# One product for rope and values, and a reordered opening, in the projection stage of a causal attention kernel

**Trace summary.** How to read it: one execution, slowest core, us unless ns; L and a number is a source line. 1 busy time by engine, 2 the same in 40 slices (tenths; PEclk the granted TensorE clock), 3 DMA queues, 4 the chain that set the end, 5 groups by cost and what they waited for, 6 DMA issues and landing times. The chain is left out here.

```text
span 423.1 us, 7853 instructions
## 1 busy us (share of the span) xinstructions
PE 379.0 (90%) x2554; PEld 173.4 (41%) x2554; DVE 348.1 (82%) x727; ACT 324.7 (77%) x388; POOL 150.3 (36%) x180
## 2 busy tenths in 40 slices
PE   3997999999999999999999999979698989999980
PEld 2763332322332322332322333223246668787750
DVE  5898888889988899988889988898956997959442
ACT  2367999999899999899999998967645555655550
POOL 4159114234311233510232500136276723627220
PEclk9997999999999999999999999989988999999995
DMA  5157396964610211410111200000000000000000
GB/s 156 32 157 215 99 307 169 294 213 120 181 37 3 60 48 37 112 37 0 44 59 47 74 2 0 2 0 2 2 2 0 2 0 2 25 0 25 2 25 25
DMA packets 18965, 27.67 MB, mean 65 GB/s; under 512 B 4436, under 2 KB 10196, under 8 KB 18932
## 3 DMA queue, kind: packets, MB, share of 16 engines
q0 software_dynamic: 7472, 15.48, 13.2%
q1 hardware_dynamic: 11468, 11.88, 9.7%
HBM read 20.00 MB, written 7.34 MB: 65 GB/s over the span
## 5 line engine op out<-in xcount | busy, mean ns | idle before, releaser
L623 ACT ACTIVATE p_sb<-ps 128x1024 f32<-128x1024 f32 x272 | 252.9, 1097 | 18.8 <-PE ps L1047 18.6
L1068 PE MATMUL ps<-p_sb,v_quad 128*9 128x512 f32 (+3 forms) x1280 | 147.4, 543 | 8.6 <-DVE p_sb L797 5.0
L797 DVE TENSOR_SCALAR p_sb<-p_sb 128x1024 f32<-128x1024 f32 x192 | 131.7, 711 | 18.8 <-ACT p_sb L623 18.4
L1047 PE MATMUL ps<-q_st,k_st 48*128 48x512 f32 (+3 forms) x640 | 114.8, 428 | 4.8 <-ACT p_sb L623 3.2
L1047 PEld LDWEIGHTS ps<-q_st,k_st 48*128 48x128 f32 x640 | 52.4, 186 | 110.3 <-ACT p_sb L623 96.6
L475 POOL DMA_DIRECT2D k_st<-k_parts x64 | 39.4, 628 | 53.8 <-PE ps L1047 45.9
L806 DVE SCALAR_TENSOR_TENSOR p_sb<-p_sb,msk 128x512 f32<-128x512 f32 (+1 forms) x80 | 48.0, 600 | 7.1 <-ACT p_sb L623 6.9
L461 POOL TENSOR_TENSOR rstd<-var_eps,neg_half 128x4 f32<-128x4 f32 x14 | 17.3, 1235 | 97.4 <-DVE var_eps L699 97.3
L678 ACT ACTIVATE gf<-ps,sc_sb 128x512 f32<-128x512 f32 x32 | 22.1, 690 | 35.8 <-PE ps L1144 35.8
L467 POOL DMA_DIRECT2D q_st<-q_parts x32 | 23.5, 750 | 63.1 <-PE ps L1047 48.9
L1068 PEld LDWEIGHTS ps<-p_sb,v_quad 128*9 128x9 f32 x1280 | 20.8, 89 | 57.2 <-issue 35.6
(11 more groups left out here) (116 smaller groups left out, 389.6 us busy)
## 6 DMA issues: line engine op xcount, KB each, us to landing
k_st<-k_parts POOLq DMA_DIRECT2D x64, 96.0 KB, 2.7
q_st<-q_parts POOLq DMA_DIRECT2D x32, 192.0 KB, 3.5
q_parts<-part SPq DMA_DIRECT2D x32, 64.0 KB
k_parts<-part SPq DMA_DIRECT2D x32, 64.0 KB
w_hi<-in_h POOLq DMA_DIRECT2D x1, 2048.0 KB, 14.6
w_all<-in_h SPq DMA_DIRECT2D x1, 2048.0 KB, 17.5
x_sb<-in_x SPq DMA_DIRECT2D x4, 256.0 KB, 3.7
q_parts<-part SPq DMA_DIRECT2D x32, 32.0 KB
```

The lines of the kernel that those rows point to most:

```text
L623: act.activation(p_sb[:, s % PBUF, 2 * half:2 * half + 2, :], ps[:, slot:slot + 2, :], ACT.Exp, scale=SCALE).then_inc(exp_done, 1)
L797: i = dve.tensor_scalar(p, p, LO, HI, ALU.max, ALU.min)
L1047: i = pe.matmul(ps[:, 2 * SLOT[h] + bank, first:first + TILE - c0], k_st[rows, kb // NB, key:key + 128], q_st[rows, t, hp * TILE + c0:(hp ...
L1068: i = pe.matmul(ps[32 * head:32 * head + VW, B_ACC + t % 2, c0:], v_quad[:, kb, head, :], p_sb[:, s % PBUF, 2 * unit + bank, first:first + ...
```

**Old kernel.**

| what | value |
|---|---|
| time, median of 3 (lowest, highest) | 425.7 us (422.94, 426.71) |
| profiled execution: its own time, its span | 424.92 us, 423.1 us |
| busy share of the span, TensorE / VectorE / ScalarE | 90% / 82% / 77% |
| granted TensorE clock, mean of the span | 0.967 |
| last VectorE, ScalarE work of the projection ends | 33.02 us, 33.19 us |
| last product of the tile that starts at 23.40: values, 8 records | 1.06 us |
| one tile's norm on VectorE, 4 instructions | 1.11 us |
| exponentials on ScalarE, 272 of 1024 columns | 252.9 us busy, 18.8 us idle before them |

**Reference program.**

```python
h = layernorm(x)                                   # 2048 x 128
c_q, c_kv = h @ W_DQ, h @ W_DKV                    # latent width 32
Q = concat([c_q @ W_UQ, rope(c_q @ W_QR)])         # 16 heads, 8 + 4
K = concat([c_kv @ W_UK, rope(h @ W_KR)])          # the rotated key is shared by all heads
V = c_kv @ W_UV
attn = softmax(causal(clip(Q @ K.T, -80, 80)) / sqrt(12)) @ V
x = x + layernorm(attn @ W_O)
x = x + layernorm(ffn(layernorm(x)))
```

**Patch.** The weights for rope and values stand side by side in one tile of 208 columns, and one product per block writes both; two blocks share a PSUM bank. The values are copied out ahead of the third high part, and the next tile's merged product waits for that copy. The first tile is normalised ahead of the second's statistics. The table is turned behind the first tile's content products. The norms of tiles 2 and 3 run on ScalarE, as an activation with a scale and a shift that VectorE prepares. The table is loaded ahead of the later tiles of x.

```diff
...
         wu_sb = sb("wu_sb", [LAT, 512], stack=proj)
         wdT = sb("wdT", [LAT, 2 * 128], stack=proj)
         w_qk = sb("w_qk", [128, 2, 128], stack=proj)
-        w_r = sb("w_r", [128, RC], stack=proj)
-        w_v = sb("w_v", [128, 128], stack=proj)
+        w_rv = sb("w_rv", [128, RC + 128], stack=proj)
         tab_rows = sb("tab_rows", [2 * DR, S], stack=proj)
         xn = sb("xn", [128, KB, D], stack=proj)
         xnT = sb("xnT", [128, 2, TILE], stack=proj)
...
 
         ps = ctx.enter_context(nc.psum_tensor("ps", [128, 8, TILE], F32))
 
-        B_TR, B_A, B_RT, B_V = 0, 1, 4, 5
-        B_FOLD, B_FOLD_R, B_WT, B_TAB = 5, 2, 4, 3
+        B_TR, B_RT, B_AV = 0, 1, 4
+        B_FOLD, B_FOLD_R, B_WT, B_TAB = 5, 2, 4, 6
         B_QK = ((2, 6), (3, 7))
 
         B_ACC = 6
...
             sp.dma_start(id_sb[:], ident).then_inc(id_in, 16)
             sp.dma_start(wd_sb[:], wdown).then_inc(wd_in, 16)
             sp.dma_start(wu_sb[:], wup[0:LAT]).then_inc(up_in, 16)
-            for t in range(1, NT):
-                load_x(t)
             for g in range(2):
                 src = table[g, 0:4 * DR].rearrange("(f pair h) n -> h pair f n", pair=2, h=4)[0]
                 sp.dma_start(tab_rows[DR * g:DR * (g + 1), :], src).then_inc(tab_in, 16)
+            for t in range(1, NT):
+                load_x(t)
             for i in range(2):
                 sp.dma_start(msk[:, 128 * i:128 * (i + 1)], mask).then_inc(late_in, 16)
             sp.dma_start(wo_sb[:], wo).then_inc(late_in, 16)
...
 
                 act.wait_ge(tr_done, t + 1)
                 if t > 1:
-                    act.wait_ge(v_done, t - 1)
+                    act.wait_ge(qk_done, 2 * (t - 1))
                 act.activation(xnT[:, t % 2, :], ps[:, B_TR, :], ACT.Copy).then_inc(xnT_ready, 1)
 
             def split_hi(n, t):
...
             act.activation(wdT[:], ps[0:LAT, B_WT, 0:256], ACT.Copy).then_inc(wdT_ready, 1)
             act.wait_ge(folded, 1)
             act.activation(w_qk[:], ps[:, B_FOLD, :].rearrange("p (n r) -> p n r", n=2)[:, :, 0:128], ACT.Copy)
-            act.activation(w_v[:], ps[:, B_FOLD, 384:512], ACT.Copy).then_inc(w_ready, 1)
+            act.activation(w_rv[:, RC:], ps[:, B_FOLD, 384:512], ACT.Copy).then_inc(w_ready, 1)
+            def norm_x(t):
+
+                act.wait_ge(shift_ready, t - 1)
+                for n in range(NB):
+                    i = act.activation(xn[:, NB * t + n, :], x_sb[:, NB * t + n, :], ACT.Identity,
+                                       bias=shift[:, t - 2, n:n + 1], scale=rstd[:, t, n:n + 1])
+                i.then_inc(xn_ready, 1)
+
             copy_xnT(0)
             for t in range(NT):
                 split_hi(0, t)
                 split_hi(1, t)
                 if t + 1 < NT:
                     copy_xnT(t + 1)
+
+                act.wait_ge(rope_mul, t + 1)
+                act.wait_ge(filled, 2)
+                values = ps[:, B_AV:B_AV + 2, :].rearrange("p b (n c) -> p (b n) c", c=256)[:, :, RC:RC + 128]
+                act.activation(v_all[:, NB * t:NB * (t + 1), :, :].rearrange("p n q (h v) -> p n (q h) v", v=VW)[:, :, :, 0:DH],
+                               values.rearrange("p n (h v) -> p n h v", v=DH), ACT.Copy).then_inc(v_copied, 1)
                 split_hi(2, t)
-
-                act.wait_ge(v_done, t + 1)
-                act.wait_ge(filled, 2)
-                act.activation(v_all[:, NB * t:NB * (t + 1), :, :].rearrange("p n q (h v) -> p n (q h) v", v=VW)[:, :, :, 0:DH],
-                               ps[:, B_V, :].rearrange("p (n h v) -> p n h v", n=NB, v=DH), ACT.Copy).then_inc(v_copied, 1)
+                if t + 2 < NT:
+                    norm_x(t + 2)
 
             def exps(q, s):
 
...
 
                 dve.wait_ge(rope_in, t + 1)
                 dve.wait_ge(tab_ready, 1)
-                raw = ps[:, B_A, 0:NB * RC].rearrange("p (n g e) -> p n g e", n=NB, e=RG)
+                raw = ps[:, B_AV:B_AV + 2, :].rearrange("p b (n c) -> p (b n) c", c=256)[:, :, 0:RC].rearrange("p n (g e) -> p n g e", e=RG)
                 cos, sin = (tab[:, NB * t:NB * (t + 1), i, :].unsqueeze(2) for i in range(2))
                 dve.tensor_tensor(rope[0][:], raw, cos.to_broadcast([128, NB, NQ + 1, RG]), ALU.mult)
                 dve.tensor_tensor(rope[1][:, :, :, 0:RG // 2], raw[:, :, :, RG // 2:RG], sin[:, :, :, 0:RG // 2].to_broadcast([128, NB, NQ + 1, RG // 2]), ALU.mult)
...
                 dve.tensor_tensor(dst[:, :, :, 0, :], q_terms[0], q_terms[1], ALU.add)
                 dve.tensor_tensor(dst[:, :, :, 1, :], k_terms[0], k_terms[1], ALU.add).then_inc(rope_done, 1)
 
-            w_r_dst = w_r[:].rearrange("p (q pair f h) -> p pair q f h", q=NQ + 1, pair=2, f=2)
+            w_r_dst = w_rv[:, 0:RC].rearrange("p (q pair f h) -> p pair q f h", q=NQ + 1, pair=2, f=2)
 
             def fold_kr():
 
...
                                 ps[:, B_TAB, 0:KB * 2 * DR].rearrange("p (k r) -> p k r", k=KB).unsqueeze(3).to_broadcast([128, KB, 2 * DR, 4])
                                 ).then_inc(tab_ready, 1)
 
+            def shift_x(t):
+
+                dve.wait_ge(rstd_ready, t + 1)
+                dve.scalar_tensor_tensor(shift[:, t - 2, :], mv[:, t, :, 0], -1.0, rstd[:, t, :], ALU.mult, ALU.mult).then_inc(shift_ready, 1)
+
             stats_x(0)
             fold_kr()
-            stats_x(1)
             norm_x(0)
             fold_qr()
+            stats_x(1)
             stats_x(2)
+            norm_x(1)
+            stats_x(3)
             copy_table()
-            norm_x(1)
+            shift_x(2)
+            shift_x(3)
             rotate(0)
-            stats_x(3)
             for t in range(NT):
                 if t > 0:
                     rotate(t)
                 split_lo(0, t)
                 split_lo(1, t)
                 split_lo(2, t)
-                if t + 2 < NT:
-                    norm_x(t + 2)
 
             dve.wait_ge(part_lo[0], NT)
             dve.wait_ge(part_lo[1], NT)
...
             def rope_inputs(t):
 
                 wait(pe, rope_mul, t)
+                wait(pe, v_copied, t)
                 for n in range(NB):
-                    i = pe.matmul(ps[:, B_A, n * RC:(n + 1) * RC], xnT[:, t % 2, n * 128:(n + 1) * 128],
-                                  w_r[:], start=True, stop=True)
+                    i = pe.matmul(ps[:, B_AV + n // 2, 256 * (n % 2):256 * (n % 2) + RC + 128], xnT[:, t % 2, n * 128:(n + 1) * 128],
+                                  w_rv[:], start=True, stop=True)
                 i.then_inc(rope_in, 1)
 
             def content(n, t):
 
                 wait(pe, part_lo[n], t - 1)
-                if (n, t) == (1, 0):
+                if (n, t) == (0, 1):
                     pe.wait_ge(tab_ready, 1)
                 pe.matmul(ps[:, B_QK[n][t % 2], :], w_qk[:, n, :], xnT[:, t % 2, :], start=True, stop=True).then_inc(qk_done, 1)
 
...
                 pe.wait_ge(rope_done, t + 1)
                 wait(pe, part_lo[2], t)
                 transpose4(B_RT, lambda n: roped[:, t % 2, n, :]).then_inc(roped_T, 1)
-
-            def values(t):
-
-                wait(pe, v_copied, t)
-                for n in range(NB):
-                    i = pe.matmul(ps[:, B_V, n * 128:(n + 1) * 128], xnT[:, t % 2, n * 128:(n + 1) * 128],
-                                  w_v[:], start=True, stop=True)
-                i.then_inc(v_done, 1)
 
             pe.wait_ge(id_in, 16)
             pe.wait_ge(wd_in, 16)
...
             pe.matmul(ps[:, B_FOLD, 0:128], wdT[:, 0:128], wu_sb[:, 0:128], start=True, stop=True)
             pe.matmul(ps[:, B_FOLD, 256:512], wdT[:, 128:256], wu_sb[:, 256:512], start=True, stop=True).then_inc(folded, 1)
             turn_x(0)
-            pe.wait_ge(tab_in, 32)
-            for k in range(KB):
-                m = pe.transpose(ps[:, B_TAB, 2 * DR * k:2 * DR * (k + 1)], tab_rows[:, 128 * k:128 * (k + 1)], id_sb[0:2 * DR, 0:2 * DR])
-            m.then_inc(tab_T, 1)
+            def turn_table():
+
+                pe.wait_ge(tab_in, 32)
+                for k in range(KB):
+                    m = pe.transpose(ps[:, B_TAB, 2 * DR * k:2 * DR * (k + 1)], tab_rows[:, 128 * k:128 * (k + 1)], id_sb[0:2 * DR, 0:2 * DR])
+                m.then_inc(tab_T, 1)
+
             pe.wait_ge(w_ready, 2)
             for t in range(NT):
                 pe.wait_ge(xnT_ready, t + 1)
                 rope_inputs(t)
                 content(0, t)
                 content(1, t)
+                if t == 0:
+                    turn_table()
                 if t + 1 < NT:
                     turn_x(t + 1)
                 turn_roped(t)
-                values(t)
 
             def scores(q, h):
 
```

More of the change, by code:

```diff
@@ L161, in build @@
         rstd = sb("rstd", [128, LNB, NB])
+        shift = sb("shift", [128, 2, NB])
         neg_half = sb("neg_half", [128, 2 * NB])
@@ L263, in build @@
         qk_done = sem("qk_done")
-        v_done = sem("v_done")
+        shift_ready = sem("shift_ready")
```

**Forecast.** The change acts in the 33.5 us projection; attention starts when it ends and is bound by the exponentials. Opening 1.3, tiles 0.5 and last tile 0.3 make 2.1 us, 425.7 to 427.7; predicted 427.5 us, range 424 to 431.

**Outcome.** Slower: a run takes 0.68% more time than it did.

| | before | after |
|---|---|---|
| median (lowest, highest), 20 runs each | 424.87 us (422.94, 426.71) | 428.16 us (424.48, 432.37) |
| ratio to before, 95% interval | | 1.0068, 1.0045 to 1.0092 |
| profiled execution: its time, its span | 424.92, 423.1 us | 427.79, 425.9 us |
| granted clock, mean of the span | 0.967 | 0.971 |

What follows compares the result with a forecast made beforehand.

Steps and rivals of the forecast that it cites:

- The opening's order: Projection's first tile: first merged product at 10.1 instead of 11.90, rotated tile turned near 19.4 (before 17.2), 1.3 us lost.
- The clock: TensorE's wait of some 2 us for the first rotation: the granted clock may fall to slow, 3 us more per tile.
- The sum: Start of attention, passed to the end: 1.3 + 0.5 + 0.3 = 2.1 us later; 425.7 becomes 427.7.
- the case that ends slower by over 1%: Projection: the clock falls to slow while TensorE waits for the first rotation, giving 431 to 434 us; chance 0.15.
- The steady tile: Projection's steady tiles: 5.0 us instead of 4.75 from product to product; two tiles lose 0.25 each.
- a chain through ScalarE's three copies: Steady tile: next merged product waits for the values copy, behind second high part and transposed copy; 5.0 us in all.
- 1.45 us for the merged product: Steady tile: 832 merged columns at 1.92 us per 1024 take 1.45 us, against 0.85 until content starts before.
- The 0.6 us that the merge was to save TensorE: Steady tile: merging saves TensorE some 0.6 us, as products of 1.02 and 1.06 become 1.45.
- The norms: Steady tiles: the norms leave VectorE (1.11 us each), which no longer ends the tile; no separate gain given.
- The last tile: Projection's last tile: rope, values copy, third high part, low part; 5.7 us to the first scores, against 5.4 before.
- the prediction's three terms: Projection: opening loses 1.3 us, two steady tiles 0.5 (0.25 each), last tile 0.3.
- let the late start pass to the end nearly whole: From projection to kernel end: attention is bound by the exponentials, so a shift of its start passes nearly whole.

**Why the prediction was right in its verdict, and where its terms were off.**

The prediction was 427.5 us, no change by 1%; measured were 428.16 us and a ratio of 1.0068 (1.0045 to 1.0092). The main cause of the slowdown is the table turned behind the first tile's content products: with that alone put back the kernel took 425.53 us, ratio 1.0013 (0.9991 to 1.0036), and the first exponential came at 35.05 us instead of 38.29 (34.09 before). With the merge alone undone it took 427.52 us, ratio 1.0060 (1.0040 to 1.0079).

- **The opening's order.** The prediction said that the first merged product would start at 10.1, content end near 15.9, and the first rotation then stand uncovered, so that the rotated tile would be turned near 19.4. Measured: 9.74, 16.1 and 19.84. The chain was right: table at 16.04, its copy at 17.23, rotation at 18.03, and TensorE waiting 2.05 us at its end. The second tile's product was put at 19.9 and came at 20.74. The gain at the front, 2.16 us, was paid back twice: tile 0 took 11.00 us instead of 6.65.
- **The clock.** The sum left it at its fast level after that wait, and put its fall into the case that ends slower by over 1%, at 3 us more for each tile. It did fall, to 0.50 in the 2.2 us behind the wait. This is the term that was left out of the sum. It cost about 1.4 us up to the attention, since it lasted from 19.2 to 22.6 us, about half a tile, and not for whole ones: with two products of no use put into the wait the clock stayed at 1.00, and the first exponential came 17.09 us behind the turn of the first rotated tile instead of 18.45 (at 36.70 us instead of 38.29).
- **The steady tile.** Predicted 5.0 us against 4.75, by a chain through ScalarE's three copies; measured 5.12. The cause is shown: with the values of three tiles not copied a tile took 4.57 us. One term of that chain, 1.45 us for the merged product, does not follow from its source: 832 columns at 1.92 us per 1024 are 1.56. From start to start the merged product took 1.48 us, so the 1.45 fits by luck. The 0.6 us that the merge was to save TensorE were 0.26 (1.48 us from start to start instead of 0.85 and 0.89).
- **The norms.** The prediction gave their move off VectorE no value of its own. With the products separate and the table early, but the norms still on ScalarE, two tiles took 4.38 and 4.55 us instead of 4.85 and 4.75 from rope product to rope product. The merge hides this gain behind its own wait. That the gain comes from the norms is argued and not shown, as no run put them back on VectorE. In that kernel the move also brought a wait: the shifts stood ahead of the first rotation and waited 1.22 us for GpSimd. With them behind it the attention started at 33.64 us and one run took 422.35 us beside 425.41 us before, which one run can't tell from chance.
- **The last tile.** Predicted 5.7 us from its first product to the first scores, against 5.4; measured 5.90, against 5.40. With the products separate and the table early it is 5.40 again, and with the merge the scores wait for the last low part, no more for the copied values.
- **The sum.** Predicted 2.1 us to the first scores; measured 4.20: 2.16 gained to the first product, 4.35 lost in tile 0, 1.14 in tile 1, 0.37 in tile 2, 0.50 in the last. By the prediction's three terms, the opening lost 2.2 us and not 1.3, the two tiles behind it 1.5 and not 0.5, the last tile 0.5 and not 0.3. The prediction let the late start pass to the end nearly whole, but the whole kernel lost only 2.9 us by the ratio and 2.8 by the two spans. So two errors cancelled in part, and that the time landed close to the forecast is partly luck. (The forecast started from 425.7 us, and the median of 20 runs before is 424.87; 425.7 and 2.1 also make 427.8, not 427.7.) By the trace 3.86 us are still there at the last exponentials (302.93 and 306.79) and 3.68 at the first feed-forward product. At the second one, 310.25 and 312.47, 2.22 are left: in the profile of before the first product ran at the slow clock, in the profile after at the fast one. At the end of the span it is 2.8.

The first feed-forward product before, then after:

```profile
306.71 0.77 PE L1144 MATMUL ps<-xTh,w_hi 128*128 128x512 f32 x1 [2.68 <-issue]
```

```profile
310.39 0.47 PE L1157 MATMUL ps<-xTh,w_hi 128*128 128x512 f32 x1 [2.49 <-issue]
```

With the late table undone alone, and with the merge undone alone, this product starts fast and the slow level comes one product later; with the two added products it starts slow, as before; with late table and merge both undone it is fast, and so is the next. Whether the change moves this dip or chance does, one profile of each can't tell; that the move explains the 1.5 us was not tested. The times of the kernel after spread with the clock, too: its five shortest runs (424.48 to 425.47 us) had a mean granted clock of 0.977 to 0.981, its seven longest (430.06 us and more) one of 0.955 to 0.959.

The two parts, the late table and the merge, don't add up simply. By the start of the first exponential the late table costs 3.24 us with the merge and 2.89 without, the merge 0.70 us with the late table and 0.35 without. By the times (ratios times 425 us) the late table costs 2.3 and 3.7 us, the merge 0.3 and 1.7 us, each uncertain by about 1.4 us, by their intervals. Both ways the table is the larger part.

The merge's 0.70 and 0.35 us are too small, as each comparison hides a part. With the table late, the profile with separate products had the slow clock from 17.7 to 24.5 us, the one with the merge from 19.2 to 22.6. With the table early, the profile with separate products had x arrive late, and its first rotation started 0.75 us later. Both are left out when the time is counted from the turn of the first rotated tile, with the table early and the products behind it at the fast level in both: to the first exponential it is 17.34 us with the merge and 16.24 without. So by the traces the merge costs 1.1 us, which lies between the 0.3 and the 1.7. What is left of the change besides table and merge (the early first norm, the norms on ScalarE, VectorE's statistics ahead of the table's copy, the table's early load) was not taken apart: together the attention started 0.6 us later with it than before, at a ratio of 0.9973 (0.9947 to 0.9998).

**What to carry to other kernels.**

When an operation is moved back off the front of a chain, find out who needs its result first, and count that consumer's own chain (here copy 0.7 and rotation 1.75 us) as uncovered from the new place on. Merging two products saves passes, but joins their buffers too: the merged one can't start before the slower of the two readers has finished, and if that reader is third in another engine's queue, the wait (0.55 us a tile) is larger than what the passes save (0.26 us). And an idle stretch of TensorE is to be priced with and without the slow clock behind it: here it was 2.05 us of waiting and about 1.4 us after it, while another wait of 2.5 us in the same trace cost nothing more.

**What the runs showed of the hardware that was not expected.**

- The slow level came behind a wait of 2.05 us: granted clock 1.00 at 16.00 to 17.80, 0.50 at 19.80 to 22.00. With the products separate and the table late it came in a wait of 2.06 us, with products of 128 and 80 columns at 1.91 and 1.83 us instead of 1.06 and 1.02. With both undone TensorE waited 1.80 us for the first rotation, and the product behind it still took 1.02 us. But the length of the wait doesn't settle it: where the feed-forward begins, TensorE waited 2.49 us in the kernel after and the clock stayed at 1.00, and 2.68 us in the kernel before and it fell to 0.50. The windows behind these waits, after and then before:

```profile
310.40:312.00 1.60, 1.60 (x12) 0.76 (x12) 0.51 (x6) 0.69 (x1) 1.02 (x1) 1.00 0.04 10
```

```profile
306.70:309.00 2.30, 2.29 (x8) 1.27 (x12) 0.54 (x4) 0.69 (x1) 1.85 (x2) 0.50 0.04 7
```

- In the first 16 us the clock column reads 1.00 in both kernels, though the products take as long as at 0.50 elsewhere (80 columns 2.00 us instead of 1.02). There the level has to be read from the durations.
- A 208-column product of 32-bit floats costs less than two of 80 and 128 (1.65 us for four against 1.02 and 1.06 for four each), and at the slow level as well (3.11 against 2.00 and 1.91 us).
- The norm costs ScalarE more than VectorE: four instructions of 128 columns took 1.63 us against 1.11. The Trainium skill, "ScalarE: Activation LUTs", section "What ACT_TABLE_LOAD costs", gives 186 ns and 0.833 ns per column, 93 ns more for each pointer operand, and an overlap of 93 ns: by those figures an estimate of 1.64 us for four with scale and bias from memory, and the trace agrees.
